# Decoder layer on eight cores: who scales the quantised gate and up weights back, and in what order VectorE works

**Trace summary.** One profiled execution on the slowest core, in us unless ns is written; L12 is line 12 of the kernel. 1 busy time (PEld: TensorE's weight loads), 2 busy tenths in 40 slices (PEclk: granted clock), 3 DMA queues, 4 the chain that ended last, 5 costly groups with the idle time before them and its releaser, 6 DMA issues.

```text
span 301.0 us, 4950 instructions; the slowest of 8 cores (296.7 to 301.0 us)
## 1 busy us (share of the span) xinstructions
PE 205.1 (68%) x1688; PEld 138.1 (46%) x1688; DVE 259.9 (86%) x477; ACT 152.4 (51%) x339; POOL 179.1 (60%) x139
## 2 busy tenths in 40 slices
PE   0045366475937667567497686888878897979974
PEld 0044245354826557536265554555544443434431
DVE  3699989999989999947498999999979599998773
ACT  1247455554446434437476777777756223414331
POOL 4388989786868666351153263366534368887770
PEclk9999999998555777958877999999979999979999
DMA  7993302222213622789816816811000000010102
GB/s 174 269 307 126 103 33 73 70 74 70 72 70 83 230 96 115 146 237 223 268 37 126 190 37 147 170 38 35 0 2 1 2 0 0 0 37 0 38 0 70
DMA packets 20249, 28.37 MB, mean 94 GB/s; under 512 B 1536, under 2 KB 9728, under 8 KB 20224
## 3 DMA queue, kind: packets, MB, share of 16 engines
q1 hardware_dynamic: 20144, 27.92, 35.2%
q10 hardware_dynamic: 80, 0.13, 0.1%
HBM read 22.81 MB, written 5.24 MB: 93 GB/s over the span
## 4 chain that ended last, share of the span: by engine, by line
DVE 42%; issue 20%; PE 13%; POOL 13%; DMA 5%; ACT 2%; SPq 2%; POOLq 1%; DVEq 0%; ACTq 0%
DVE w_grid L943 4%; DVE nmx L800 4%; DMA x_in<-in_x_dram 3%; DVE pt L812 3%; DVE top L857 3%; DVE w_top L709 3%; PE psum L1338 3%; POOL w_q L590 3%; PE psum L1377 3%; DMA qk_parts<-parts 2%; POOL w_y L582 2%; POOL iq L647 2%; DVE w_pow L714 2%; DVE inter L884 2%; DVE stats L408 2%
## 5 line engine op out<-in xcount | busy, mean ns | idle before, releaser
L637 POOL TENSOR_TENSOR d_q<-d_grid,d_pow 128x512 bf16<-128x512 bf16 x16 | 16.7, 1047 | 56.7 <-DVE d_grid L792 56.7
L590 POOL TENSOR_TENSOR w_q<-w_grid,w_pow 128x1024 bf16<-128x1024 bf16 x16 | 32.5, 2033 | 20.5 <-DVE w_grid L952 20.4
L1338 PE MATMUL psum<-ident,p 128*128 128x128 f32 x160 | 27.4, 309 | 19.9 <-DVE pt L812 19.7
L930 DVE SCALAR_TENSOR_TENSOR w_y<-w_abs,w_y 128x1024 f32<-128x1024 bf16 x16 | 38.6, 2411 | 0.0
L1102 ACT ACTIVATE p<-psum,nmx 128x512 f32<-128x512 f32 (+3 forms) x64 | 33.3, 528 | 8.8 <-DVE nmx L800 8.8
L1031 ACT ACTIVATE w_abs<-w_y 128x1024 bf16<-128x1024 f32 x16 | 16.9, 1057 | 38.6 <-POOL w_y L582 38.6
L582 POOL TENSOR_TENSOR w_y<-w_raw,w_r 128x1024 f32<-128x1024 f32 x16 | 33.5, 2094 | 4.3 <-DVE w_r L719 4.3
L1399 PE MATMUL psum<-w_gu,xq_t 128*128 128x512 bf16 x128 | 31.4, 392 | 0.8 <-ACT xq_t L1135 0.8
L1338 PEld LDWEIGHTS psum<-ident,p 128*128 128x128 f32 x160 | 20.0, 157 | 24.4 <-DVE pt L812 24.4
L800 DVE TENSOR_REDUCE nmx<-psum 128x2 f32<-128x1024 f32 (+3 forms) x32 | 26.2, 818 | 5.7 <-PE psum L1324 5.6
L1446 PE MATMUL psum<-ident_b,w_q 128*128 128x128 bf16 x128 | 14.1, 277 | 24.5 <-POOL w_q L590 24.4
(11 more groups left out here) (113 smaller groups left out, 570.7 us busy)
## 6 DMA issues: line engine op xcount, KB each, us to landing
stack<-qk_parts SPq DMA_DIRECT2D x24, 256.0 KB, 7.2
w_raw<-in_w_gate_dram SPq DMA_DIRECT2D x16, 256.0 KB, 3.0
w_raw<-in_w_up_dram SPq DMA_DIRECT2D x16, 256.0 KB, 4.0
d_raw<-in_w_down_dram SPq DMA_DIRECT2D x16, 256.0 KB, 5.6
qk_parts<-parts SPq DMA_DIRECT2D x8, 512.0 KB, 5.2
x_in<-in_x_dram SPq DMA_DIRECT2D x4, 256.0 KB, 9.8
wq_raw<-in_wq_t_dram SPq DMA_DIRECT2D x1, 1024.0 KB, 13.0
wo_sb<-in_wo_t_dram SPq DMA_DIRECT2D x1, 1024.0 KB, 11.4
```

What stands on the lines that cost most here:

```text
L590: pool.tensor_tensor(in_blocks(flat(w_q[:, j % 2])), in_blocks(flat(w_grid[:, j % 2])), spread(w_pow[:, j % SCALES], NB), ALU.mult).then_i ...
L930: sum_done = count(dve.scalar_tensor_tensor(out=total, in0=magnitude, scalar=W_FLOOR, in1=y, op0=ALU.max, op1=ALU.add))
L1338: last = pe.transpose(where(label)[:, 0, kt * P:(kt + 1) * P], p2[:, (4 * u + hh) % P2_RING, kt * P:(kt + 1) * P], ident[:])
```

**Starting point.**

- time, median of 3 runs: 304.67 us
- span of the profiled execution (slowest core, 7): 301.0 us
- spans of the eight cores: 296.7 to 301.0 us
- VectorE busy: 259.9 us, 86%
- GpSimd busy: 179.1 us, 60%
- ScalarE busy: 152.4 us, 51%
- TensorE busy: 205.1 us, 68%
- chain that ended last, by engine: VectorE 42%, issue 20%, TensorE 13%, GpSimd 13%, DMA 5%

**Reference program.**

```python
x = x + dilated_attention(layernorm(x))              # 16 heads, segments of 128, every second row
x = x + cross_attention(layernorm(x), ctx, Wq, Wkv, Wout)   # causal, 16 heads of 32
x = x + ffn(layernorm(x), w_gate, w_up, w_down)

def _quantize_mx(x, ebits, mfrac, emax_elem, max_norm):     # BLOCK = 32, along the last axis
    xb = x.reshape(shp[:-1] + (shp[-1] // BLOCK, BLOCK))
    amax = jnp.max(jnp.abs(xb), axis=-1, keepdims=True)
    sexp = jnp.floor(jnp.log2(jnp.where(amax == 0, 1.0, amax))) - emax_elem
    scale = jnp.exp2(sexp)
    q = _quantize_elem(xb / scale, ebits, mfrac, max_norm) * scale
    return q.reshape(shp)

def _mx_linear(x, w):
    return jnp.einsum('bsh,oh->bso', _q_act(x), _q_w(w))

gate, up = _mx_linear(x, w_gate), _mx_linear(x, w_up)       # w_gate, w_up: 2048 x 512
return _mx_linear(jax.nn.silu(gate) * up, w_down)
```

**Patch.** GpSimd's pass `scaled_back` is removed. VectorE does the same multiplication, right behind the clip, from the same tiles (`w_grid` by `w_pow` read with step zero over the 32 elements of a block, to `w_q`). The block maxima move to the end of a step and run three steps ahead; sum, rounding, clip and multiplication of a step stand together; the inverses of step j + 2, which release GpSimd's scaling up, come behind the multiplication. The division of the self-attention's output (`take_out1`) is split: the reciprocals stay between rounding and clip, the rest comes behind the maxima. VectorE's wait before the rounding for `w_grid` to be free is gone, and the wait for `w_q` to be free (`w_turned`) is VectorE's.

```diff
--- before.py
+++ after.py
@@ -582,14 +582,6 @@
                     pool.tensor_tensor(in_blocks(flat(w_y[:, j % 2])), in_blocks(flat(w_raw[:, j % RAW])),
                                        spread(w_r[:, j % SCALES], NB), ALU.mult).then_inc(S["wy_ready"], 1)
 
-                def scaled_back(j):
-                    pool.wait_ge(S["wclip_ready"], j + 1)
-                    if j >= 2:
-
-                        pool.wait_ge(S["w_turned"], j - 1)
-                    pool.tensor_tensor(in_blocks(flat(w_q[:, j % 2])), in_blocks(flat(w_grid[:, j % 2])),
-                                       spread(w_pow[:, j % SCALES], NB), ALU.mult).then_inc(S["wgrid_scaled"], 1)
-
                 def attend(j):
                     t, part = divmod(j, PARTS)
                     if part == 0 and t + 1 < T:
@@ -620,7 +612,6 @@
                 scaled_rows(1)
                 power(pool, 1, 0)
                 for j in range(STEPS):
-                    scaled_back(j)
                     if j + 2 < STEPS:
                         scaled_rows(j + 2)
                     low_inputs(j)
@@ -721,11 +712,16 @@
 
                 link, mark, until = chain(dve, "dve_chain")
 
-                def take_out1(t):
+                def invert_sums1(t):
 
                     label = ("out1", t)
                     until_filled(dve, label)
-                    link(dve.reciprocal(rcp1[:, t % 2, :], where(label)[:, 0, D // 2:D // 2 + H // 2]))
+                    return mark(dve.reciprocal(rcp1[:, t % 2, :], where(label)[:, 0, D // 2:D // 2 + H // 2]))
+
+                def take_out1(t, inverted):
+
+                    label = ("out1", t)
+                    until(inverted)
                     if t >= 2:
 
                         dve.wait_ge(S["x1_ready"], t - 1)
@@ -915,41 +911,51 @@
 
 
                 link(dve.memset(tmp1[:], 0.0))
+                tops = [block_maxima(j) for j in range(3)]
                 for j in range(2):
-                    inverse(j, powers(j, block_maxima(j)))
+                    inverse(j, powers(j, tops[j]))
+                top_done = tops[2]
                 for j in range(STEPS):
                     later = j + 2 < STEPS
-                    y = total = flat(w_y[:, j % 2])
+                    total = flat(w_y[:, j % 2])
                     magnitude = flat(w_abs[:, j % 2])
                     grid = flat(w_grid[:, j % 2])
+                    dve.wait_ge(S["wabs_ready"], j + 1)
+                    sum_done = count(dve.scalar_tensor_tensor(out=total, in0=magnitude, scalar=W_FLOOR, in1=total,
+                                                              op0=ALU.max, op1=ALU.add))
                     if later:
-                        top_done = block_maxima(j + 2)
+                        pow_done = powers(j + 2, top_done)
                     else:
-                        down_done = maxima_down(j + 2 - STEPS)
-                    dve.wait_ge(S["wabs_ready"], j + 1)
-                    sum_done = count(dve.scalar_tensor_tensor(out=total, in0=magnitude, scalar=W_FLOOR, in1=y,
-                                                              op0=ALU.max, op1=ALU.add))
+                        down_pow = powers_down(j + 2 - STEPS, down_top)
+                    dve.wait_ge(S["w_chain"], sum_done)
+                    rounded_done = count(dve.scalar_tensor_tensor(out=grid, in0=magnitude, scalar=W_FLOOR, in1=total,
+                                                                  op0=ALU.max, op1=ALU.subtract, reverse1=True))
+                    takes = j % PARTS == 1 and 1 <= j // PARTS <= T
+                    if takes:
+                        inverted = invert_sums1(j // PARTS - 1)
                     if j == 0:
                         dve.wait_ge(x_loaded[0], 32)
                         moments_of(dve, link, x_in[:, 0, :], 1, 0)
-                    if later:
-                        top_done = powers(j + 2, top_done)
-                    else:
-                        down_done = powers_down(j + 2 - STEPS, down_done)
-                    dve.wait_ge(S["w_chain"], sum_done)
-                    if j >= 2:
-
-                        dve.wait_ge(S["wgrid_scaled"], j - 1)
-                    rounded_done = count(dve.scalar_tensor_tensor(out=grid, in0=magnitude, scalar=W_FLOOR, in1=total,
-                                                                  op0=ALU.max, op1=ALU.subtract, reverse1=True))
-                    if later:
-                        inverse(j + 2, top_done)
-                    else:
-                        inverse_down(j + 2 - STEPS, down_done)
-                    if j % PARTS == 1 and 1 <= j // PARTS <= T:
-                        take_out1(j // PARTS - 1)
                     dve.wait_ge(S["w_chain"], rounded_done)
                     dve.tensor_scalar(grid, grid, W_MAX, -W_MAX, ALU.min, ALU.max).then_inc(S["wclip_ready"], 1)
+                    dve.wait_ge(S["wclip_ready"], j + 1)
+                    if j >= 2:
+
+                        dve.wait_ge(S["w_turned"], j - 1)
+                    dve.tensor_tensor(in_blocks(flat(w_q[:, j % 2])), in_blocks(grid), spread(w_pow[:, j % SCALES], NB),
+                                      ALU.mult).then_inc(S["wgrid_scaled"], 1)
+
+
+                    if later:
+                        inverse(j + 2, pow_done)
+                    else:
+                        inverse_down(j + 2 - STEPS, down_pow)
+                    if j + 3 < STEPS:
+                        top_done = block_maxima(j + 3)
+                    elif j < STEPS - 1:
+                        down_top = maxima_down(j + 3 - STEPS)
+                    if takes:
+                        take_out1(j // PARTS - 1, inverted)
                     if j in WQ_LOW_AT:
 
                         dve.wait_ge(S["w_high"], 2)
```

**Forecast.** VectorE was taken to set the pace in the first 130 us. Savings of 17.8, 7.3, 2.2 and 0.7 us against costs of 18.5, 2, 5 and 0.5 us gave -2 us: 302.3 us, range 298.5 to 306.5.

**Outcome.** Slower: a run takes 0.57% more time than it did.

The changed kernel takes 306.85 us (median of 20 runs, 305.13 to 311.02), the kernel before 304.98 us beside it. The ratio is 1.0057, with a 95% interval of 1.0038 to 1.0076: 0.6% slower, where 0.8% faster was forecast, and just above the range.

What follows compares the result with a forecast made beforehand.

Steps and rivals of the forecast that it cites:

- The stack wait: End of the first stage: first query part stored some 3 us later, so the stacks may cost 0.5 us.
- The removed waits: VectorE's sum and power passes in the 16 steps: less waiting for GpSimd, 17.8 us and 7.3 us removed.
- The splits of the query weights: Two 2.29 us splits on VectorE's path: about 2.2 us removed.
- The multiplications: Added on VectorE: 16 of about 1.22 us each, 18.5 us less the overlap of neighbours.
- the zero step: Reading the multiplication's input with step zero should cost nothing extra.
- The collisions: GpSimd's three low-part subtractions and four residual adds still collide, statistics wait longer: about 5 us more than today.
- The wait of one pass for the one right before it: Clip and multiplication on VectorE now wait for the pass right before them: about 2 us in all.
- The hop at the end: End of the first stage: the last weights reach TensorE 0.7 us sooner.
- The sum of -2 us: Total of all forecast terms for the kernel's time: 2 us less, later stages keeping their length.
- The named way to be slower: GpSimd's upscaling pass collides with the next sum pass in most steps: 16 x 0.7 us of waiting, 314 us.

**Why the kernel became slower, and the prediction wrong.**

The main cause is where the change puts VectorE's passes at the two ends of the first stage. At the start three block maxima stand ahead of everything that GpSimd needs, and the first clip comes 1.4 us later. At the end a pass whose result goes through memory to TensorE is late, and TensorE waits 2.8 us for it. The multiplication on VectorE pays in sum: with both delays undone and the rest of the change kept, the kernel takes 302.91 us, 0.55% faster than before (ratio 0.9945, interval 0.9914 to 0.9976), where the full change is 0.57% slower. With the multiplication alone moved and the old order kept, it takes 303.09 us (ratio 0.9963, 0.9934 to 0.9991). These two intervals overlap, so no run shows that the new order gains anything over the move alone.

- **The stack wait was the term of the sum that failed (0.5 us forecast, 2.8 measured).** The low part of the first query projection (the remainder of a result that is split into a high and a low part) stands in a step's tail. It is stored, read back as the first stack, and needed right behind the last weights. The prediction saw that it would come 3 us later against that end, and put this at 0.5 us, as if there were slack. There was none: before, the stack was issued at 120.34 us (median of the cores) and TensorE started at 131.25, 10.9 us later; after, 11.1 us pass, now with a wait of 2.8 us in sight. Two of the eight cores had already waited 0.3 and 0.4 us for it before. With that one pass run earlier, the wait goes and the kernel takes 304.99 us. The multiplication has a share in this delay: before, the stack is issued 10.2 us ahead of the turning of the last weights, in the changed kernel 7.5 us, with the move alone 8.8 (TensorE waits 0.8 us) and with the new order alone 9.3 (0.5 us).
- **The start of the stage was missing from the sum (nothing forecast, 1.4 us measured).** The diff computes the block maxima of three tiles before the powers of the first, and VectorE waits for the second and third tiles' transfers while GpSimd has nothing to do. GpSimd's first pass moves from 6.65 to 11.25 us and the first clip from 17.06 to 18.48. With the old start put back the first clip comes at 15.59, so 2.9 us were lost there, 1.5 of them a gain of the new order (rounding ahead of the wait for the input rows) that never showed. That kernel takes 304.18 us.
- **The removed waits were right in kind and too large.** Forecast were 17.8 us less in the sum passes and 7.3 in the power passes; measured 13.6 (38.6 to 25.0 us) and 5.1 (10.0 to 4.9). The prediction let GpSimd's scaling up end before the next sum pass; in four of the sixteen steps it does not, and the sum pass takes 1.90 to 2.03 us there, about 2.5 us more than forecast in all. It also read a wait into the power masks of nearly every step before the change; only five of sixteen had one (1.88 us three times, 1.24 and 1.25), and their mean of 0.625 us came from these. The splits of the query weights gave their 2.1 of 2.2 us. The multiplications came at 1.225 us each, as forecast, and the zero step cost nothing.
- **The collisions were foreseen.** About 5 us were forecast for GpSimd's low-part subtractions and residual adds. The three subtractions hold up one sum pass (2.25 us) and two masks (1.24 and 1.25 us), 3.2 us in all. The second norm's statistics wait 5.1 us for GpSimd's adds in place of 2.3, since the division now stands right ahead of them; with the old order and the multiplication on VectorE they waited for no add at all. The wait of one pass for the one right before it, put at 2 us, came to about 2.6: counted from their start to the start of the next pass, all rounding passes between first and last clip take 18.5 us in place of 17.1, and all clips 6.8 in place of 5.6. Together, first to last clip is 0.6 us shorter (110.97 to 110.36) where the terms gave 1.8.
- **The hop at the end was right.** From the last clip to the last weights turned it was 2.47 us and is 1.75, 0.7 less.
- **Sum.** -0.6 + 1.4 - 0.7 puts the last turned weights where they were (130.50 and 130.59 us). The stack adds 2.8, and the first cross scores come at 134.20 in place of 131.25, 3.0 us later where 2 us sooner was forecast. Of these 5 us the stack is 2.3, the start 1.4 and the middle of the stage 1.2. (The sum of -2 us makes 302.7 of 304.67 us; the 302.3 that it states is 0.4 lower than its own sum.) The median span grew by 1.9 us only. Behind the last cross scores the cores of either kernel take 75.6 to 78.5 us, with medians of 76.85 before and 75.75 after, so the missing 1 us lies within the scatter between cores; its cause was not looked into.
- **The named way to be slower came true in part only.** GpSimd's scaling up colliding with the next sum pass in most steps would have given 314 us; it did so clearly in the four steps named above, and the sum pass averaged 1.565 us.

That the two engines exclude each other in these passes showed already before the change: a power mask of 0.17 us took 1.88 and ended as GpSimd's pass ended. The Trainium skill (SBUF — State Buffer, "SBUF: two separate sides") calls the ports that the two share an exclusive lock, held for the whole instruction, so that the later one fully blocks. By that rule who starts first decides who pays, and the traces agree: in the kernel with the multiplication alone moved, with the multiplication 0.1 us ahead, GpSimd took 2.88 us and VectorE 1.23; with GpSimd's residual add 0.4 us ahead, VectorE took 2.17.

**What to carry to other kernels.**

Where two engines exclude each other, moving a pass can pay even onto the busier one: here 19.6 us of multiplications replaced 20.8 us of waiting in VectorE's other passes. But a reordering is to be priced at both ends of its stage: what the first tile now waits for, and which result that leaves the stage (a store, a reload) is produced later against its end. Read the slack of such a transfer in the trace, from its issue to its first reader on every core, before giving its delay a discount.

**What the runs showed that was not expected.**

- A pass that waits for two semaphores starts with the later one. The inverses looked like the release of GpSimd's scaling up, and in the changed order they are (37.4 us of its waits). In the old order with the multiplication moved the clip is (26.7 of 31.1 us), and this kept the moved multiplication at 1.23 us in ten of sixteen steps, with no regrouping.
- The new order without the move costs 1.6% (309.52 us). A power mask of 0.17 us averaged 1.2 us there, 19.2 us for the sixteen, since in nine of them it waited for the rest of one of GpSimd's large passes.
- A pass with one of its two inputs in PSUM was not held up: in the changed kernel the low part of the turned input ran beside GpSimd's pass (99.90 to 101.81 us), and neither took longer than alone (0.68 and 1.91 us):

```profile
99.90 1.91 POOL L582 TENSOR_TENSOR w_y<-w_raw,w_r 128x1024 f32<-128x1024 f32 x1 [2.74 <-DVE w_r L710]
...
100.86 0.68 DVE L740 TENSOR_TENSOR x_t<-psum,x_t 128x512 fp32r<-128x512 f32 x1
```
